# One AdaLN block on eight cores: f16 folds, own-group planes in turn through banks 4 to 7, and the engine queues laid out anew

## The chip, the cores and the metric

The kernel runs as one program on all 8 cores of one Trainium2 chip. Each core works on its own half of one sequence and writes its own part of the output; no core waits for another. The metric is the device time of the slowest core in microseconds (us). Five engines of a core matter here: TensorE (PE in the rows, its weight loads PEld), VectorE (DVE), ScalarE (ACT), GpSimd (POOL) and SyncE (SP), which starts the transfers.

## The reference

```python
mod = (_silu(L0_c) @ L0_wmod).reshape(B, 6, 1, -1)          # sa, ca, ga, sb, cb, gb
h = _layernorm(x) * (1 + ca) + sa                            # x: 4 x 1024 x 128
x_in, x_skip = silu(h @ W1 + b1), silu(h @ W2 + b2)          # 128 -> 512
z = sigmoid(x_in @ Wz + bz);  h_tilde = x_in @ Wh + bh       # 512 -> 512, the two large products
hs = associative_scan(a = 1 - z, b = z * h_tilde)            # along the sequence
x = x + ga * ((x_skip + hs) @ Wo + bo)                       # 512 -> 128
h = _layernorm(x) * (1 + cb) + sb
x_attn = _layernorm(h, ln_g, ln_b) @ attn_w + attn_b + h
y = gelu(x_attn @ w1[e] + b1[e]) @ w2[e] + b2[e]             # expert e of 8, by position
x = x + gb * gelu(y @ next_w + next_b)
```

ga and gb are held away from zero by a sign and a maximum. All arrays are float32.

## The kernel before, in words

A core takes two slots of 256 tokens in front of its own (the "front", 512 columns; they only feed the state of the scan) and two slots of its own (512 columns). Channels lie on the 128 partitions, so the hidden width of 512 is J = 4 planes, and tokens lie along the columns. The own columns are split into three parts (`PARTS`): part 0 of 256 columns, parts 1 and 2 of 128 each. `GROUPS` is the front as group 0 and the three parts as groups 1 to 3.

Large products are made to near float32 precision from float16 halves: a weight and a value are split into hi and lo, and a product is three matmuls, hi*hi, lo*hi, hi*lo (`product`, L872, L873, L876). For the gate (Wz) and the hidden value (Wh) a plane of a group is 4 blocks of 3 matmuls. Weights are scaled by 64 in the split (`split_hi` L300 on POOL, L380 on ACT, `split_lo` L534 on DVE); 1/64 is taken back later. Small matrices are multiplied in float32.

The stages in order, each named by its function:

- Front end: statistics and normalisation on DVE, `transpose_n1` (L886) to channels on partitions, `turned1_high` (L389, ACT), `turned1_full` and `turned1_low` (L580, L585, DVE), W1 planes (`front_planes_high` L895, `front_planes_low` L902 and L905), `gate_front` (L938, L942) for the gate of the front, `modulation_rows` and `shift_through_attention` (L1120, L1121, L1126) between its blocks, then `own_planes`, `skip_planes` and `hidden_front` (the hidden value of the front, four planes j = 0 to 3 of 2.6 us).
- `keep_busy` (L881) multiplies zeros where TensorE would otherwise sit still near the start.
- In `hidden_front`, `mean_of_attention` runs ahead of plane 2, and plane 3 waits for `s_wa_ready` to be 2, since its bank held that mean. DVE raises it (L785) only after `driven(0, 0)` and `scanned(0, 0)` (L599, L617). `driven` makes b = z * h_tilde from a bank, `scanned` the scan.
- Own groups: for each a `gate_plane` and `hidden_plane` for j = 0 to 3, ACT's `gate_planes` (L422 z, L424 a), DVE's `driven`, `scanned`, `summed` (L625, adds the skip part), `mixed_high` (L435, ACT) and `mixed_low` (L319, POOL) for the halves of the sum, then `output_block` (L1001, L1004, L1008).
- `own_low` (L313, POOL) makes xin_lo of the own columns, four instructions; group 1's first gate plane waits for all four.
- Tail, per part: residual, layer norm 2, layer norm 3 with attention (L1024, L1032, L679, L1042), the expert's first matrix (`expand_high`, `expand_low` L1057, L1058, L1065), gelu (L450), and `contract` (L1085) with `folded` = w2 @ next_w, which `fold` (L1071) multiplies out in float32. Then gelu, gate and residual (`residual2` L708), and the store.

The order of every engine's queue is written out by hand; waits are semaphores. Nothing is moved by a scheduler. Lines in the rows are those of this kernel.

Of the kernel before, what the change touches and what calls it, by code (L numbers as in the profile page):

```python
# [48 lines left out]
WHOLE = ("wa", "wn", "dn0", "dn1")  # L49
# [31 lines left out]
def build_program():  # L81
# [9 lines left out]
    rows_d = dram_in("rows", [1, ROWS * D])  # L91
# [3 lines left out]
    with ExitStack() as ctx:  # L95
# [17 lines left out]
        down_bank = (bank[0], bank[4], bank[0])  # L113
# [6 lines left out]
        rows = sb("rows_sb", [P, ROWS * D])  # L120
        bo_rows, ab_rows = rows[:, R_BO * D:(R_BO + 1) * D], rows[:, R_AB * D:(R_AB + 1) * D]
# [15 lines left out]
        lb_wide, mean_weights = sb("lb_wide", [P, P]), sb("mean_weights", [P, P])  # L137
# [30 lines left out]
        ab_part, h2_biased = sb("ab_part", [P, D]), sb("h2_biased", [P, PT, D])  # L168
# [21 lines left out]
        s_lb_wide, s_lb_psum, s_ab = sem("s_lb_wide"), sem("s_lb_psum"), sem("s_ab")  # L190
# [73 lines left out]
        def _(sp):  # L264
# [21 lines left out]
            sp.dma_start(rows[:], rows_d.broadcast_to([P, ROWS * D])).then_inc(s_rows_in, 16)  # L286
# [9 lines left out]
        def _(pool):  # L296
            def split_hi(n, blocks):
                for i in blocks:
                    pool.wait_ge(s_raw[n][i * PIECES.get(n, 1) // J], 16)
# [982 lines left out]
```

## Time and profile before

| | |
|---|---|
| median of 3 runs | 82.35 us (82.06 to 82.39) |
| the profiled execution, its own time | 82.41 us |
| span of its slowest core (core 1), first to last instruction | 80.9 us |
| spans of the other seven | 79.2 to 80.6 us |
| granted TensorE clock of core 1 | 1.000 of full speed |
| PE busy | 73.7 us, 91% of the span |
| DVE, ACT, POOL busy | 56.3, 46.4, 23.2 us |

Times in the rows are measured from the first instruction of the core's span. Some 1.5 us of the execution's time lie around the span. A matmul's row shows a pipelined duration (0.38 us for 512 columns of f16), while matmuls that follow each other start 0.22 us apart; the chain of work that ended last counts the spacing.

### The profile page before, as it was taken

What the parts mean: (1) busy time and instruction counts of PE and PEld (TensorE: products, weight loads), DVE (VectorE), ACT (ScalarE), POOL (GpSimd) and SP (SyncE); (2) the same over time, 40 slices, a digit from 0 to 9 for tenths busy, and PEclk for the clock granted to TensorE, in tenths of its full rate; (3) what the DMA queues carried; (4) which work ended last, traced back from release to release, by engine and by line L of the source; (5) the groups of instructions that cost most, each with busy time, mean ns of one, the idle gap of its engine ahead of it and who ended that gap; (6) DMA issues with size and microseconds to landing.
All of it is one profiled execution on the core that took longest, in us unless ns stands there. A gap on an engine that the chain in (4) does not pass through costs nothing.

```text
span 80.9 us, 2040 instructions; the slowest of 8 cores (79.2 to 80.9 us)
## 1 busy us (share of the span) xinstructions
PE 73.7 (91%) x602; PEld 51.3 (63%) x602; DVE 56.3 (70%) x159; ACT 46.4 (57%) x104; POOL 23.2 (29%) x41
## 2 busy tenths in 40 slices
PE   0999459999999999999999999999999999989950
PEld 0363324446464444454468898999999999669940
DVE  2077773979969987019999908998899998752330
ACT  3312226996330899999954740378357812884940
POOL 5015363950300000992000000335426602740000
PEclk9999999999999999999999999999999999999999
DMA  0747899987541000000000000000000000000022
GB/s 0 227 122 161 225 366 326 253 262 173 202 188 44 0 0 4 0 0 0 0 8 0 0 0 0 0 4 8 0 0 12 0 0 0 0 12 0 4 69 61
DMA packets 3035, 5.52 MB, mean 68 GB/s; under 512 B 336, under 2 KB 976, under 8 KB 3024
## 3 DMA queue, kind: packets, MB, share of 16 engines
q1 hardware_dynamic: 2880, 5.33, 22.7%
q8 instruction: 5, 0.08, 0.4%
q10 hardware_dynamic: 144, 0.07, 0.3%
q14 instruction: 6, 0.05, 0.2%
HBM read 5.13 MB, written 0.26 MB: 67 GB/s over the span
## 4 chain that ended last, share of the span: by engine, by line
PE 82%; DMA 8%; DVE 2%; issue 2%; ACT 1%; SPq 1%; POOL 1%; DVEq 0%; ACTq 0%; POOLq 0%
PE bank L872 15%; PE bank L873 15%; PE bank L876 15%; PE bank L938 9%; DMA w_raw<-w 8%; PE bank L1085 5%; PE bank L942 4%; PE bank L1071 2%; PE bank L1004 2%; PE bank L1032 2%; PE bank L1001 1%; PE bank L1057 1%; PE bank L905 1%; PE bank L1065 1%; PE bank L1058 1%
## 5 line engine op out<-in xcount | busy, mean ns | idle before, releaser
L876 PE MATMUL bank<-xin_lo,wh_hi 128*128 128x128 f16 (+2 forms) x64 | 15.9, 272 | 0.0
L872 PE MATMUL bank<-xin_hi,wh_hi 128*128 128x128 f16 (+2 forms) x64 | 15.9, 272 | 0.0
L873 PE MATMUL bank<-xin_hi,wh_lo 128*128 128x128 f16 (+2 forms) x64 | 15.9, 272 | 0.0
L599 DVE SCALAR_TENSOR_TENSOR bb<-bank,bh,z 128x128 f32<-128x128 f32 (+2 forms) x16 | 7.4, 465 | 6.2 <-ACT z L422 4.2
L307 POOL TENSOR_TENSOR rstd<-var_eps,minus_half 128x2 f32<-128x2 f32 (+1 forms) x10 | 6.6, 661 | 12.9 <-DVE var_eps L553 12.9
L422 ACT ACTIVATE z<-bank,lead_sb 128x128 f32<-128x128 f32 (+2 forms) x16 | 7.5, 472 | 4.3 <-PE bank L876 4.2
L872 PE MATMUL bank<-xin_hi,wz_hi 128*128 128x128 f16 (+1 forms) x48 | 9.8, 237 | 0.0
L876 PE MATMUL bank<-xin_lo,wz_hi 128*128 128x128 f16 (+1 forms) x48 | 9.8, 237 | 0.0
L873 PE MATMUL bank<-xin_hi,wz_lo 128*128 128x128 f16 (+1 forms) x48 | 9.8, 237 | 0.0
L319 POOL TENSOR_TENSOR s_lo<-wh_raw,s_hi 128x256 f16<-128x256 f32 (+1 forms) x7 | 4.4, 622 | 18.2 <-ACT s_hi L435 18.2
L313 POOL TENSOR_TENSOR xin_lo<-hs,xin_hi 128x512 f16<-128x512 f32 x4 | 4.5, 1158 | 11.6 <-ACT xin_hi L412 11.6
L881 PE MATMUL bank<-zeros 128*128 128x512 f16 x14 | 6.1, 581 | 1.9 <-DVE zeros L742 1.9
L876 PEld LDWEIGHTS bank<-xin_lo,wh_hi 128*128 128x128 f16 x64 | 6.3, 98 | 2.1
L424 ACT ACTIVATE a<-bank,minus_bz 128x128 f32<-128x128 f32 (+2 forms) x16 | 7.6, 473 | 0.0
L873 PEld LDWEIGHTS bank<-xin_hi,wh_lo 128*128 128x128 f16 x64 | 6.3, 98 | 2.0
L872 PEld LDWEIGHTS bank<-xin_hi,wh_hi 128*128 128x128 f16 x64 | 6.3, 98 | 2.0
L435 ACT ACTIVATE s_hi<-wh_raw 128x256 f16<-128x256 f32 (+1 forms) x8 | 2.9, 363 | 6.4 <-DVE wh_raw L625 6.4
L938 PE MATMUL bank<-xin_hi,wz_hi 128*128 128x512 f16 x16 | 6.1, 379 | 0.0
L938 PE MATMUL bank<-xin_hi,wz_lo 128*128 128x512 f16 x16 | 6.1, 379 | 0.0
L617 DVE TENSOR_TENSOR_SCAN hs<-a,bb 128x512 f32<-128x512 f32 x4 | 4.9, 1225 | 0.7 <-DVE bb L599 0.7
L625 DVE SCALAR_TENSOR_TENSOR wh_raw<-hs,skip 128x128 f32<-128x128 f32 (+1 forms) x12 | 4.8, 410 | 0.3 <-DVE hs L617 0.2
L389 ACT ACTIVATE xm_hi<-bank,shift,scale 128x256 f16<-128x256 f32 (+1 forms) x3 | 1.9, 635 | 5.4 <-PE bank L886 5.4
(140 smaller groups left out, 178.2 us busy)
## 6 DMA issues: line engine op xcount, KB each, us to landing
wz_raw<-wz SPq DMA_DIRECT2D x4, 256.0 KB, 7.3
wh_raw<-wh SPq DMA_DIRECT2D x2, 512.0 KB, 10.0
w_raw<-w SPq DMA_DIRECT2D x2, 256.0 KB, 6.6
up_raw<-up SPq DMA_DIRECT2D x2, 256.0 KB, 13.1
dn_raw<-dn SPq DMA_DIRECT2D x2, 256.0 KB, 12.9
mid_sb<-mid SPq DMA_DIRECT2D x1, 384.0 KB, 8.7
lead_sb<-lead SPq DMA_DIRECT2D x1, 271.5 KB, 3.3
lead_sb<-own SPq DMA_DIRECT2D x1, 256.0 KB, 7.0
```

Of the source, the lines that this page charges most:

```text
L307: nc.gpsimd.tensor_tensor(rstd[n][:, at], var_eps[n][:, at], minus_half[:, 0:len(tiles)], ALU.pow).then_inc(s_rstd[n], 1)
L313: nc.gpsimd.tensor_tensor(xin_lo[:, j, N:], xin_plane(1, j), xin_hi[:, j, N:], ALU.subtract).then_inc(s_xin_lo1, 1)
L422: nc.scalar.activation(z[:, j, at], gate_bank(grp, j), ACT.Sigmoid, scale=UNSCALE, bias=cols[:, C_BZ + j:C_BZ + j + 1]).then_inc(s_z, 1)
L424: nc.scalar.activation(a[:, j, at], gate_bank(grp, j), ACT.Sigmoid, scale=-UNSCALE, bias=minus_bz[:, j:j + 1]).then_inc(s_a, 1)
L599: nc.vector.scalar_tensor_tensor(out=bb[:, j, at], in0=hidden_bank(grp, j), scalar=bh64[:, j:j + 1], in1=z[:, j, at], op0=ALU.add, op1=ALU ...
L617: nc.vector.tensor_tensor_scan(hs[:, j, GROUPS[grp]], a[:, j, at], bb[:, j, at], state, ALU.mult, ALU.add).then_inc(s_scan, 1)
L625: nc.vector.scalar_tensor_tensor(out=out[:, j, part_cols(p)], in0=hs[:, j, GROUPS[p + 1]], scalar=UNSCALE, in1=skip[:, j, part_cols(p)], o ...
L872: nc.tensor.matmul(psum, w_hi[n][:, block, w_cols], v_hi, start=first, stop=False)
L873: nc.tensor.matmul(psum, w_lo[n][:, block, w_cols], v_hi, start=False, stop=False)
L876: return nc.tensor.matmul(psum, w_hi[n][:, block, w_cols], v_lo, start=False, stop=final)
L881: nc.tensor.matmul(psum[:], zeros[:, 0:P], zeros[:], start=True, stop=True)
L938: nc.tensor.matmul(bank[4 + j][:], w["wz"][:, i, plane(j)], xin_hi[:, i, 0:N], start=i == 0 and w is w_hi, stop=False)
```

## The change

It does these things.

1. The folds w2 @ next_w are made of f16 halves, three matmuls a block instead of one in float32. For that next_w, w2 of both experts are split too: ten new instructions, five hi on POOL (`split_hi_whole`) and five lo on DVE; of them up0 and up1 (the experts' w1) are moved, hi from ACT to POOL, lo on DVE from behind the front's scans to ahead of them.
2. The bias of the attention (attn_b and the part from ln_b) becomes a column, added where xa is read from its bank, instead of a row that POOL adds to h2 (`biased` L328). `lb_wide` on POOL and one 128x128 float32 matmul become a 128x1 one.
3. `turned1_full` of the first two turns goes from DVE to ACT. TensorE turns set 1 before the W1 planes of set 0, and all four W1-lo matmuls run ahead of the wait for xm_lo.
4. In all own groups wz planes go to banks 4 and 5 and wh planes to banks 6 and 7 in turn, so that a plane waits for the reader of the plane two before it. Groups' gate, hidden and output planes are interleaved on TensorE, and the queues of ACT, DVE and POOL follow.
5. `next_bias_product` moves into `mean_of_attention`, its column is made on DVE just ahead of what was L785; plane 3 of `hidden_front` now waits for `s_next_bias` as well.
6. Part 2's contraction has a bank of its own (7), and the last `mixed_low` on DVE goes to POOL.

```diff
-WHOLE = ("wa", "wn", "dn0", "dn1")
+WHOLE = ("wa",)
...
-        down_bank = (bank[0], bank[4], bank[0])
+        down_bank = (bank[0], bank[4], bank[7])
...
         def gate_bank(grp, j):
-            return (bank[4 + j % 2] if grp == 1 else bank[4 + j])[:, 0:GROUPS[grp].stop - GROUPS[grp].start]
+            return (bank[4 + j % 2] if grp else bank[4 + j])[:, 0:GROUPS[grp].stop - GROUPS[grp].start]
 
         def hidden_bank(grp, j):
-            return (bank[j] if grp == 0 else bank[6 + j % 2] if grp == 1 else bank[4 + j]
-                    )[:, 0:GROUPS[grp].stop - GROUPS[grp].start]
+            return (bank[6 + j % 2] if grp else bank[j])[:, 0:GROUPS[grp].stop - GROUPS[grp].start]
...
+            def split_hi_whole(n):
+                pool.wait_ge(s_raw[n][0], 16)
+                nc.gpsimd.tensor_scalar(w_hi[n][:], raw[n][:], WSCALE, 1.0, ALU.mult, ALU.mult).then_inc(s_w_hi[n], 1)
...
             rsqrt(1, 2, X_SETS[2])
             rsqrt(1, 3, X_SETS[3])
+            pool.wait_ge(s_xm_lo, 3)
+            for n in ("up0", "up1", "wn", "dn0", "dn1"):
+                split_hi_whole(n)
             own_low()
...
             for k in range(2):
                 turned1_high(k)
+                turned1_full(k)
             front_planes()
...
-            gate_planes(0)
-            for n in ("up0", "up1"):
-                split_hi(n)
...
-            turned1_full(0)
             turned1_low(0)
             split_lo("w1")
-            turned1_full(1)
             turned1_low(1)
...
             gate_rows()
             gate_residual1()
-            attention_bias()
+            for n in ("up0", "up1", "wn", "dn0", "dn1"):
+                split_lo(n)
             dve.wait_ge(s_bias, 2)
             driven(0, 0)
             scanned(0, 0)
+            next_bias_column()
             dve.wait_ge(s_wa_mean, 1)
             nc.vector.tensor_tensor(raw["wa"][:, 0], raw["wa"][:, 0], bank[3][:, 0:D], ALU.subtract).then_inc(s_wa_ready, 1)
             for j in range(1, J):
                 driven(0, j)
                 scanned(0, j)
-            for n in ("up0", "up1"):
-                split_lo(n)
             split_lo("wo", wo_gated)
...
                     if j == 2:
                         mean_of_attention()
                     if j == 3:
+                        pe.wait_ge(s_next_bias, 1)
                         pe.wait_ge(s_wa_ready, 2)
...
             def gate_plane(grp, j):
...
+                pe.wait_ge(s_a, J * grp + j - 1)
+                if grp == 1 and j == 0:
+                    pe.wait_ge(s_xin_lo1, J)
...
             def hidden_plane(grp, j):
                 if grp == 1 and j < 2:
                     pe.wait_ge(s_a, J)
-                elif grp == 1:
-                    pe.wait_ge(s_b, J + j - 1)
                 else:
-                    pe.wait_ge(s_a, J * grp + j + 1)
+                    pe.wait_ge(s_b, J * grp + j - 1)
...
+            def fold(e, j):
...
+                at, n = folded_bank[e][:, plane(j)], f"dn{e}"
+                nc.tensor.matmul(at, w_hi[n][:, 0, plane(j)], w_hi["wn"][:, 0], start=j == 0, stop=False)
+                nc.tensor.matmul(at, w_lo[n][:, 0, plane(j)], w_hi["wn"][:, 0], start=False, stop=False)
+                mm = nc.tensor.matmul(at, w_hi[n][:, 0, plane(j)], w_lo["wn"][:, 0], start=False, stop=j == J - 1)
...
-            for j in range(J):
-                gate_plane(1, j)
-            for j in range(J):
-                hidden_plane(1, j)
...
+            gate_plane(1, 0)
+            gate_plane(1, 1)
+            hidden_plane(1, 0)
+            hidden_plane(1, 1)
+            gate_plane(1, 2)
+            gate_plane(1, 3)
+            hidden_plane(1, 2)
+            hidden_plane(1, 3)
+            gate_plane(2, 0)
+            hidden_plane(2, 0)
+            output_block(0, 0)
```

TensorE's queue at the front end, before: fillers of zeros, the turns of set 0, one filler, the W1-hi matmuls of set 0, the turns of set 1, two fillers, W1-hi of set 1, and then W1-lo (w_lo) and x-lo (xm_lo) in turn.

```order
L881 MATMUL bank<-zeros 128x512 x3
L886 MATMUL bank<-ident,n 128x128 x2
L881 MATMUL bank<-zeros 128x512
L895 MATMUL bank<-xm_hi,w_hi 128x256 x4
L886 MATMUL bank<-ident,n 128x128 x2
L881 MATMUL bank<-zeros 128x512 x2
L895 MATMUL bank<-xm_hi,w_hi 128x256 x4
L902 MATMUL bank<-xm_hi,w_lo 128x512
L905 MATMUL bank<-xm_lo,w_hi 128x512
```

The same place in the changed kernel.

```order
L899 MATMUL bank<-zeros 128x512 x3
L904 MATMUL bank<-ident,n 128x128 x2
L899 MATMUL bank<-zeros 128x512
L904 MATMUL bank<-ident,n 128x128 x2
L899 MATMUL bank<-zeros 128x512
L913 MATMUL bank<-xm_hi,w_hi 128x256 x4
L899 MATMUL bank<-zeros 128x512
L913 MATMUL bank<-xm_hi,w_hi 128x256 x4
L920 MATMUL bank<-xm_hi,w_lo 128x512 x4
L923 MATMUL bank<-xm_lo,w_hi 128x512 x4
```

The turns of set 1 moved ahead of set 0's W1 matmuls, and the four w_lo matmuls stand ahead of the first that needs xm_lo.

DVE's queue from the making of xg (the residual's input, just before the front's scans) on, before:

```order
L735 TENSOR_TENSOR xg<-lead_sb,rows_sb 128x128 x4
L740 TENSOR_TENSOR rows_sb<-rows_sb,ab_part 128x128
L599 SCALAR_TENSOR_TENSOR bb<-bank,bh,z 128x512
L617 SCALAR_TENSOR_TENSOR hs<-a,bb 128x512
L785 TENSOR_TENSOR mid_sb<-mid_sb,bank 128x128
```

The same place in the changed kernel; L799 is what was L785, the one TensorE's plane 3 waits for.

```order
L754 TENSOR_TENSOR xg<-lead_sb,bo_rows 128x128 x4
L562 SCALAR_TENSOR_TENSOR up_lo<-up_raw,up_hi 128x512 x2
L562 SCALAR_TENSOR_TENSOR wn_lo<-mid_sb,wn_hi 128x128
L562 SCALAR_TENSOR_TENSOR dn_lo<-dn_raw,dn_hi 128x512 x2
L632 SCALAR_TENSOR_TENSOR bb<-bank,bh,z 128x512
L649 SCALAR_TENSOR_TENSOR hs<-a,bb 128x512
L721 TENSOR_SCALAR next_bias<-bank,lead_sb 128x2
L799 TENSOR_TENSOR mid_sb<-mid_sb,bank 128x128
```

Five splits now stand ahead of the front's first `driven`, and the bias column ahead of L799.

POOL's queue from the last column broadcast to `own_low` (xin_lo), before:

```order
L333 TENSOR_SCALAR lb_wide<-ones,lead_sb 128x128
L307 TENSOR_TENSOR rstd<-var_eps,minus_half 128x2 x2
L313 TENSOR_TENSOR xin_lo<-hs,xin_hi 128x512 x4
L319 TENSOR_TENSOR s_lo<-wh_raw,s_hi 128x256 x4
```

The same place in the changed kernel:

```order
L327 TENSOR_SCALAR silu_wide<-ones,silu_c 128x128
L310 TENSOR_TENSOR rstd<-var_eps,minus_half 128x2 x2
L304 TENSOR_SCALAR up_hi<-up_raw 128x512 x2
L304 TENSOR_SCALAR wn_hi<-mid_sb 128x128
L304 TENSOR_SCALAR dn_hi<-dn_raw 128x512 x2
L316 TENSOR_TENSOR xin_lo<-hs,xin_hi 128x512 x4
L322 TENSOR_TENSOR s_lo<-wh_raw,s_hi 128x256 x4
```

Five hi splits came in ahead of `own_low`, and the broadcast of ln_b is gone.

## Rows read from the trace of the kernel before

**Rows 1.** The page: busy time (us, share, instructions), then the chain by engine

```profile
PE 73.7 (91%) x602; PEld 51.3 (63%) x602; DVE 56.3 (70%) x159; ACT 46.4 (57%) x104; POOL 23.2 (29%) x41
...
PE 82%; DMA 8%; DVE 2%; issue 2%; ACT 1%; SPq 1%; POOL 1%; DVEq 0%; ACTq 0%; POOLq 0%
```

**Rows 2.** Core 1 by stretches: length, busy time of each engine, granted clock, DMA

```profile
41.50:60.00 18.50, 18.50 (x242) 17.31 (x241) 15.51 (x35) 8.32 (x25) 3.45 (x5) 1.00 0.00 1
60.00:69.50 9.50, 9.46 (x124) 8.92 (x122) 9.25 (x41) 5.38 (x15) 4.26 (x8) 1.00 0.01 3
```

**Rows 3.** Timeline, front end, all engines: start us, us, engine, line, instruction

```profile
7.92 0.57 ACT L389 ACTIVATE xm_hi<-bank,shift,scale 128x256 f16<-128x256 f32 x1 [1.38 <-PE bank L886]
9.15 0.60 PE L895 MATMUL bank<-xm_hi,w_hi 128*128 128x256 f16 x4 [1.04 <-POOL w_hi L300]
9.24 0.43 DVE L585 TENSOR_TENSOR xm_lo<-xm,xm_hi 128x256 f16<-128x256 f32 x1
10.64 1.25 POOL L300 TENSOR_SCALAR wz_hi<-wz_raw 128x512 f16<-128x512 f32 x2 [1.78 <-DMA wz_raw<-wz]
12.31 0.38 PE L905 MATMUL bank<-xm_lo,w_hi 128*128 128x512 f16 x1 [0.73 <-DVE xm_lo L585]
12.78 0.69 ACT L396 ACTIVATE xin_hi<-bank,lead_sb 128x512 f16<-128x512 f32 x1 [2.16 <-PE bank L905]
13.82 0.38 PE L938 MATMUL bank<-xin_hi,wz_hi 128*128 128x512 f16 x1
```

**Rows 4.** Timeline of core 5, POOL's splits beside DVE's

```profile
13.18 1.87 POOL L300 TENSOR_SCALAR wz_hi<-wz_raw 128x512 f16<-128x512 f32 x2 [1.25 <-DMA wz_raw<-wz]
...
12.87 0.69 DVE L589 TENSOR_TENSOR xin_lo<-xin,xin_hi 128x512 f16<-128x512 f32 x1 [0.39 <-ACT xin L396]
13.48 1.10 DVE L534 SCALAR_TENSOR_TENSOR wz_lo<-wz_raw,wz_hi 128x512 f16<-128x512 f32 x1
14.49 1.09 DVE L589 TENSOR_TENSOR xin_lo<-xin,xin_hi 128x512 f16<-128x512 f32 x1
```

**Rows 5.** Timeline of core 1, DVE, POOL and TensorE from 25 to 49 us

```profile
25.78 2.49 DVE L534 SCALAR_TENSOR_TENSOR wh_lo<-wh_raw,wh_hi 128x512 f16<-128x512 f32 x4
29.86 0.69 DVE L729 TENSOR_TENSOR wo_raw<-wo_raw,gates 128x512 f32<-128x512 f32 x1 [0.17 <-DVE gates L722]
30.86 0.90 DVE L735 TENSOR_TENSOR xg<-lead_sb,rows_sb 128x128 f32<-128x128 f32 x4
32.49 2.27 POOL L313 TENSOR_TENSOR xin_lo<-hs,xin_hi 128x512 f16<-128x512 f32 x2 [11.57 <-ACT xin_hi L412]
36.11 0.75 DVE L599 SCALAR_TENSOR_TENSOR bb<-bank,bh,z 128x512 f32<-128x512 f32 x1 [4.15 <-ACT z L422]
38.18 0.26 DVE L785 TENSOR_TENSOR mid_sb<-mid_sb,bank 128x128 f32<-128x128 f32 x1
38.87 0.38 PE L872 MATMUL bank<-xin_hi,wh_hi 128*128 128x512 f16 x1
41.46 0.27 PE L872 MATMUL bank<-xin_hi,wz_hi 128*128 128x256 f16 x1
48.43 0.48 DVE L599 SCALAR_TENSOR_TENSOR bb<-bank,bh,z 128x256 f32<-128x256 f32 x1 [1.93 <-PE bank L876]
```

**Rows 6.** The chain that ended last: start us, us, what

```profile
19.81 0.12 PE bank L1121 x2
19.92 0.33 PE bank L1126 x2
...
64.17 0.11 PE bank L1004 x2
...
67.52 0.89 PE bank L1071 x8
```

**Rows 7.** Timeline of core 1, the tail's last pieces

```profile
69.51 0.27 PE L1057 MATMUL bank<-xa_hi,up_hi 128*128 128x256 f16 x1
77.60 0.39 PE L1085 MATMUL bank<-xin,folded 128*128 128x128 f32 x2
```

More of the change, by code:

```diff
@@ L60 @@
 C_NB = C_EB2 + POSTS
-COLS = C_NB + 1
-R_BO, R_AB = 0, 1
-ROWS = 2
+C_AB = C_NB + 1
+COLS = C_AB + 1
 LEAD_TILES = TILES // 2
@@ L228, in width, with part_of @@
             return len(PARTS[p]) * P
+        def part_of(i):
+            return [p for p in range(len(PARTS)) if i in PARTS[p]][0]
         def expert(p):
@@ L929, in mean_of_attention @@
                                  ).then_inc(s_wa_mean, 1)
+                nc.tensor.matmul(bank[3][:, D:D + POSTS], raw["wn"][:, 0], cols[:, C_EB2:C_EB2 + POSTS], start=True, stop=True
+                                 ).then_inc(s_next_bias_psum, 1)
             def gate_front(i):
@@ L1099, in turn_x1 @@
                     nc.tensor.transpose(next_bank[p][:, at:at + P], x1[:, i], ident[:])
-            def next_bias_product():
-                pe.wait_ge(s_w_lo["wo"], 1)
-                pe.wait_ge(s_b, J)
-                nc.tensor.matmul(bank[3][:, 0:POSTS], raw["wn"][:, 0], cols[:, C_EB2:C_EB2 + POSTS], start=True, stop=True
-                                 ).then_inc(s_next_bias_psum, 1)
             def modulation():
@@ L1180, in _ @@
-            attention(0)
-            fold(0, range(1, 2))
-            for j in range(2, 4):
-                output_block(2, j)
-            fold(0, range(2, J))
-            pe.wait_ge(s_b, J * LAST + 2 * J)
-            fold(1, range(2))
+            gate_plane(1, 0)
[7 more added lines that the diff above has]
+            gate_plane(2, 0)
@@ L1187, in _ @@
+            turn_h2(0)
+            hidden_plane(3, 2)
+            output_block(1, 0)
+            output_block(1, 1)
+            output_block(1, 2)
+            output_block(1, 3)
+            gate_plane(3, 3)
+            attention(0)
+            hidden_plane(3, 3)
+            residual_start()
+            fold(0, 0)
+            fold(0, 1)
+            output_block(2, 0)
             attention_turn(0)
-            fold(1, range(2, 3))
+            fold(0, 2)
+            output_block(2, 1)
@@ L1189, in _ @@
+            output_block(2, 2)
+            fold(0, 3)
             turn_h2(1)
-            fold(1, range(3, J))
+            output_block(2, 3)
             expand_high(0, 0)
             expand_low(0, 0)
+            fold(1, 0)
+            fold(1, 1)
+            fold(1, 2)
             attention(1)
+            fold(1, 3)
             expand_high(0, 1)
+            contract(0, 0)
             expand_low(0, 1)
+            attention_turn(1)
             turn_h2(2)
-            attention_turn(1)
+            contract(0, 1)
```

451 lines of the change are left out of this document (229 added, 222 removed).

## The prediction, on record before the changed kernel ran

> **What bounds the kernel now.** I read the page first, then the stretches of core 1, the chain, and the timeline of the places the change touches. TensorE is busy for 73.7 of 80.9 us and the chain that ended last is 82% TensorE's [rows 1]. From 41.5 to 60 us it has no gap at all, and from 60 to 69.5 it is busy for 9.46 of 9.50 us at full granted clock; DVE is second with 9.25 of 9.50 there [rows 2]. So the time is TensorE's queue: how soon it starts in earnest, what it holds, and where it stands still. It starts late: it waits 1.04 us for W1's hi half, then 0.73 us for xm_lo, and the first gate matmul starts at 13.82 [rows 3]. After 69.51 it works through part 0, 1 and 2 until 77.60 + 0.39 = 77.99 [rows 7]. That tail holds 12 f16 matmuls of 256 columns (1.3 us), 24 of 128 (1.35), 8 float32 passes of 256 columns and 16 of 128 for the contractions (1.76 and 1.78) and 11 small passes (1.2): 7.4 us at the spacing of the chain's rows, 0.11 us for a float32 pass of 128 columns and 0.056 for an f16 one [rows 6]. 8.5 us pass, so 1.1 us of the tail is waiting. Everything else must be bought by removing work from TensorE, or lost by making it wait.
>
> **The front end (a gain of 1.27 us).** ACT makes xm_hi of set 0 at 7.92 in 0.57 us [rows 3]. With each ACT piece at 0.57, xm of set 0 is there at 9.1, xm_hi of set 1 (its turns now need not wait for W1) at 9.6, xm of set 1 at 10.2. DVE only subtracts (0.43 us [rows 3]) and splits W1; xm_lo of set 1 is there at 10.8. TensorE: W1-hi of set 0 at 9.15 as before (W1's landing is not touched), 0.44 us, one filler of 0.22, W1-hi of set 1 until 10.25, four w_lo matmuls until 11.1, and then xm_lo is there. The first plane closes at 11.1 + 0.38, where it closed at 12.31 + 0.38. ACT's xin_hi then starts at 11.57 instead of 12.78 and is done at 12.26. The gate also needs wz_lo of block 0: POOL makes wz_hi from 10.64 to 11.89, and DVE's split comes behind it at 11.9 and takes 0.6. So gate_front starts at 12.55 instead of 13.82: 1.27 us. Bounds: 1.5 if DVE does not queue behind POOL there, 0.9 if set 1 is later than I have it. What covered xm_lo's wait is now 0.86 us of w_lo matmuls.
>
> **Smaller TensorE work (0.21 and 0.44).** The float32 128x128 matmul of ln_b (0.33 us) becomes one of a single column, of which the chain has two passes at 0.12 [rows 6]: 0.21 less. A fold block costs 0.22 (0.89 for eight passes, four blocks), three f16 matmuls of 128 columns 3 x 0.056 = 0.17 [rows 6]: eight blocks, 1.78 against 1.34, 0.44 less. next_bias_product (two columns, 0.12 by the same row) only moves. The front is thus 1.27 + 0.21 = 1.48 us earlier when `hidden_front` starts.
>
> **DVE and POOL share something (a loss of 2.5).** This is the term that decides. On core 5 POOL's two splits (0.62 each when alone, 1.25 for two in rows 3) took 1.87 us beside DVE's work, and DVE's next instructions with two SBUF operands started 1.01 us apart and took 1.09 to 1.10, where four such take 2.49 [rows 4, 5]: they take turns, and a DVE and a POOL instruction of 0.60 and 0.62 together cost 1.01. The Trainium skill (SBUF — State Buffer, "Who interferes with whom") states that a DVE instruction with two SBUF inputs and a GpSimd instruction that reads SBUF lock each other out for the whole instruction. By that rule in full a pair would cost 1.22, not 1.01.
>
> The change puts ten splits exactly there. DVE's four wh_lo start at 25.78 - 1.48 = 24.3. POOL is released at that moment for up_hi, wn_hi, dn_hi. Taking turns costs DVE three times 0.41 us, less a little for the small wn: +1.1. xg starts 5.08 us after wh_lo now [rows 5], so at 24.3 + 5.1 + 1.1 = 30.5, and is nearly done (0.90 us for four) when own_low starts, at 32.49 - 1.48 = 31.0, since ACT's planes have moved with TensorE. From 31.0 on the shared thing has to carry 0.2 of xg, the splits up_lo, wn_lo, dn_lo (4 x 0.60 + 0.2 = 2.6) and four own_low of 1.13 (2.27 for two [rows 5]), 4.5: until 38.3 without any overlap, 37.5 with the 0.2 a pair that core 5 saved. DVE waited 4.15 us for ACT's z before its first `driven` at 36.11 [rows 5]; that cover, to 34.6 after the shift, holds the 2.6 us of splits alone, and is used up by POOL. So `driven(0, 0)` starts at 37.5. The instruction that lets TensorE into plane 3 ends 38.18 + 0.26 - 36.11 = 2.33 us behind it, plus 0.2 for the bias column: 40.0. TensorE comes there at 38.87 - 1.48 + 0.12 = 37.5 [rows 5]. It stands still for 2.5 us. Queued behind that wait are plane 3, and then every own group. Bounds: nothing (DVE is let first each time, 34.6 + 2.5 = 37.1) and 3.3 (38.3, no overlap).
>
> xin_lo is no problem: own_low ends by 37, and group 1, at 41.46 now, is not before 42.6.
>
> **The own groups (nothing).** The total of TensorE's work is the same. The waits on a and b of the plane two before have cover: TensorE takes 12 x 0.056 = 0.67 us for a plane of 128 columns, 1.34 for two, and ACT, which has two pieces a plane to make, is busy for only 5.38 of 9.50 us [rows 2]. If that cover went, each of the 16 planes would show a wait of a few tenths.
>
> **The tail (a gain of 0.8).** DVE is the second busiest from 60 us on, and its group 1 starts at 48.43, 6.97 us behind the end of hidden_front (41.46), because four gate planes run ahead of the first hidden plane [rows 5]; 6.97 us is five planes of 12 matmuls of 256 columns, 1.3 us each, and the way to DVE. Now two do: three planes, some 4 us. That is 3 us more room for DVE ahead of part 0; it also loses a mixed_low. I expect 0.8 of the 1.1 us of waiting in the tail back; bounds 0 and 1.1.
>
> **The sum.** -1.27 - 0.21 + 2.5 - 0.44 - 0.8 = -0.2. The profiled execution took 82.41 us, 0.06 above the median of the three runs; 82.41 - 0.2 = 82.2. Half a per cent, 0.4 us, is what a measurement of this kernel can tell from no change, so this is no change.
>
> **The rivals.**
> *DVE is not held up.* If POOL is the one that waits (own_low has until 42 us, the hi splits have nothing behind them that is late), DVE does its splits in its old gap, TensorE finds plane 3 open, and the time is 82.41 - 1.27 - 0.21 - 0.44 - 0.8 = 79.7. For it: DVE's queue is back to back, and POOL's pieces are the ones that have to come in between. Against: core 5, where both waited in turn. Chance 0.27.
> *Turns without overlap, slower.* own_low keeps DVE out for its whole 1.13 us each time and nothing overlaps: driven at 38.3 or later, a wait of 3.3 us, and little of the tail's waiting returned since DVE starts group 1 late (0.3): 82.41 - 1.27 - 0.21 + 3.3 - 0.44 - 0.3 = 83.5. It decides from a wait of about 3 us on. This is what the skill's rule of whole-instruction locks (SBUF — State Buffer, same section) would do. Chance 0.15.
> *The clock falls in the stall.* TensorE has had no stall over 1.04 us since it began, and its granted clock is 1.00 throughout [rows 2, 3]. If the 2.5 us take it to 1.2 GHz, matmuls are twice as long for a while; if as much work as fits the stall, 2.5 us, ran at half speed, it would add 2.5: 84.7. Chance 0.05.
> *The banks in turn make TensorE wait.* A wait of 0.1 in each of 16 planes adds 1.6: 83.8. Against: the cover above. Chance 0.06.
>
> **How the numbers follow.** My forecast, a stall of 2 to 3 us that eats the front's gain, has 0.47; around 82.2 its own spread is about 0.6 us (81.5 to 82.9), so of it 0.17 is faster by over 0.5%, 0.24 within, 0.06 slower. Faster in all 0.27 + 0.17 = 0.44, rounded to 0.45; within 0.26; slower 0.06 + 0.15 + 0.05 + 0.03 = 0.29, the rest of the bank case within. The bounds together reach from 79.2 to 84.2. The range of 8 in 10 is 79.7 to 83.4: it takes in the first rival and most of the second.
>
> **What would show it.** Right: the first gate matmul at about 12.55; the DVE's wh_lo at a spacing near 1.0; a wait of TensorE of 2 to 3 us in front of plane 3 of hidden_front, released by DVE, the largest in the list of waits; DVE's up_lo and dn_lo each over 1 us; the folds at 0.17 a block; less than 0.5 us of waiting after the first expand. Wrong: no wait at plane 3 (the first rival), a granted clock below 1.00 after it (the third), or several waits of PE for ACT a or DVE b in the own groups (the fourth). The prediction fails most easily on who wins the turns between DVE and POOL, next on the front's 1.27, which rests on ACT having xm in time.

## The result: 86.8 us, 5.4% slower

| | before | changed |
|---|---|---|
| median time | 82.25 us (82.06 to 82.39, 4 runs) | 86.78 us (86.47 to 86.98, 4 runs) |
| ratio, 95% interval | | 1.054 (1.050 to 1.058) |
| profiled execution, span of its slowest core | 82.41, 80.9 us (core 1) | 86.98, 85.4 us (core 3) |
| mean granted clock of that core | 1.000 | 0.960 |

I had forecast 82.2, with a range of 79.7 to 83.4. Some executions lie in a slower state, so no time above 90 us is used, of the experiment xg first only the two of six executions without cores at a mean clock near 0.90, and a ratio leaves out every execution that was over 1.5% above the fastest of its kernel or had one die (cores 0 to 3, or 4 to 7) over 1% longer than the other at a lower clock, while a median does not.

The page of the changed kernel, its busy time and two rows of its 40 slices (a slice is 2.1 us, a digit tenths of busy time, or of full clock).

```profile
PE 75.7 (89%) x610; PEld 51.6 (60%) x610; DVE 62.2 (73%) x158; ACT 46.6 (55%) x104; POOL 25.7 (30%) x43
...
PE   1994898999999999994099999999999999999960
...
PEclk9999569999999999999956999999999999999999
```

TensorE has one hole (slices 19 and 20), and its granted clock falls twice: in the front end, and right behind the hole. The waits of TensorE in the changed kernel, core 3 (us in total, times, longest):

```profile
PE bank L890 <- DVE mid_sb L799: 3.2, 1, 3.2
PE bank L899 <- DVE zeros L756: 1.9, 1, 1.9
PE bank L904 <- DVE n L602: 1.4, 3, 0.6
PE bank L958 <- ACT xin_hi L395: 0.3, 1, 0.3
```

The first is the wait in front of plane 3 that the prediction named. The timeline of core 3 around it, VectorE, POOL and TensorE, answers to [rows 5]:

```profile
25.98 3.40 DVE L562 SCALAR_TENSOR_TENSOR wh_lo<-wh_raw,wh_hi 128x512 f16<-128x512 f32 x4
29.31 0.63 DVE L787 TENSOR_SCALAR mid_sb<-mid_sb,lead_sb 128x128 f32<-128x128 f32 x1
29.85 0.61 DVE L788 TENSOR_SCALAR minus_bz<-lead_sb 128x4 f32<-128x4 f32 x1
32.77 4.72 DVE L754 TENSOR_TENSOR xg<-lead_sb,bo_rows 128x128 f32<-128x128 f32 x4
37.41 1.28 DVE L562 SCALAR_TENSOR_TENSOR up_lo<-up_raw,up_hi 128x512 f16<-128x512 f32 x2
38.82 1.28 DVE L562 SCALAR_TENSOR_TENSOR dn_lo<-dn_raw,dn_hi 128x512 f16<-128x512 f32 x2
40.02 0.74 DVE L632 SCALAR_TENSOR_TENSOR bb<-bank,bh,z 128x512 f32<-128x512 f32 x1
42.19 0.28 DVE L799 TENSOR_TENSOR mid_sb<-mid_sb,bank 128x128 f32<-128x128 f32 x1
...
26.28 1.87 POOL L304 TENSOR_SCALAR up_hi<-up_raw 128x512 f16<-128x512 f32 x2 [5.36 <-DVE xm_lo L614]
28.82 1.62 POOL L304 TENSOR_SCALAR dn_hi<-dn_raw 128x512 f16<-128x512 f32 x2
32.69 4.65 POOL L316 TENSOR_TENSOR xin_lo<-hs,xin_hi 128x512 f16<-128x512 f32 x4 [2.25 <-ACT xin_hi L411]
...
36.26 0.38 PE L946 MATMUL bank<-mid_sb,mean_weights 128*128 128x128 f32 x2
42.61 0.38 PE L890 MATMUL bank<-xin_hi,wh_hi 128*128 128x512 f16 x1 [3.24 <-DVE mid_sb L799]
46.89 0.27 PE L890 MATMUL bank<-xin_hi,wz_hi 128*128 128x256 f16 x1
```

Three groups of VectorE's stand longer where a POOL group runs beside them: wh_lo 3.40 us where it was 2.49, the small L787 and L788 0.63 and 0.61 us where they were 0.28 and 0.17, and xg 4.72 where it was 0.90 [rows 5]: its four small pieces take as long as the four pieces of own_low beside them (4.65). The splits behind it run at their own 0.6 us, since POOL has finished. TensorE stands still until 42.61, and plane 3 then takes 4.28 us (to 46.89) where it took 2.59 [rows 5]. The stretches of the same core say why (length, busy time of each engine, then the granted clock and DMA):

```profile
40.00:42.00 2.00, 0.00 (x0) 0.00 (x0) 1.83 (x3) 0.76 (x2) 0.00 (x0) 1.00 0.00 0
42.00:44.00 2.00, 1.39 (x4) 0.53 (x5) 1.83 (x5) 0.00 (x0) 0.00 (x0) 0.72 0.00 0
44.00:46.00 2.00, 2.00 (x6) 0.76 (x5) 1.83 (x3) 0.00 (x0) 0.00 (x0) 0.50 0.03 8
46.00:48.00 2.00, 2.00 (x15) 1.35 (x14) 1.32 (x2) 0.00 (x0) 0.00 (x0) 0.93 0.00 0
```

0.50 is 1.2 GHz instead of 2.4. It happened on all eight cores of this execution. Slowest core against slowest core, by the starts of three matmuls:

| stretch | before (core 1) | changed (core 3) | difference |
|---|---|---|---|
| to the first gate matmul | 13.82 | 14.10 | +0.28 |
| from there to the first own gate matmul | 27.64 | 32.79 | +5.15 |
| from there to the end of the span | 39.44 | 38.5 | -0.9 |

### The profile page after: what moved, and what is told of

It is laid out like the page before. It is cut to its first block, busy times and chain, and to the rows that moved or that the text cites. A ratio compares the mean times of both kernels' runs of the same rounds, so it can differ in the third digit from the quotient of the medians.

```text
span 85.4 us, 2106 instructions; the slowest of 8 cores (83.4 to 85.4 us)
## 1 busy us (share of the span) xinstructions
PE 75.7 (89%) x610; PEld 51.6 (60%) x610; DVE 62.2 (73%) x158; ACT 46.6 (55%) x104; POOL 25.7 (30%) x43
## 4 chain that ended last, share of the span: by engine, by line
PE 75%; DVE 12%; DMA 4%; issue 3%; ACT 1%; POOL 1%; DVEq 0%; ACTq 0%; POOLq 0%
PE bank L890 13%; PE bank L894 13%; PE bank L891 13%; PE bank L958 8%; PE bank L1101 5%; DVE xg L754 4%; PE bank L962 4%; DMA lead_sb<-lead 4%; PE bank L913 2%; PE bank L1015 2%; DVE dn_lo L562 1%; DVE up_lo L562 1%; PE bank L1012 1%; PE bank L920 1%; PE bank L1043 1%
## 5 line engine op out<-in xcount | busy, mean ns | idle before, releaser
L890 PE MATMUL bank<-xin_hi,wh_hi 128*128 128x128 f16 (+2 forms) x64 | 16.8, 281 | 3.2 <-DVE mid_sb L799 3.2
L894 PE MATMUL bank<-xin_lo,wh_hi 128*128 128x128 f16 (+2 forms) x64 | 17.0, 284 | 0.0
L891 PE MATMUL bank<-xin_hi,wh_lo 128*128 128x128 f16 (+2 forms) x64 | 16.9, 283 | 0.0
L1101 PE MATMUL bank<-xin,folded 128*128 128x128 f32 (+1 forms) x24 | 5.1, 322 | 0.0
L618 DVE TENSOR_TENSOR xin_lo<-xin,xin_hi 128x512 f16<-128x512 f32 x4 | 2.7, 685 | 3.1 <-ACT xin L395 3.1
L890 PEld LDWEIGHTS bank<-xin_hi,wz_hi 128*128 128x128 f16 x48 | 4.7, 98 | 0.3
```

What stands on the lines that cost most here:

```text
L890: nc.tensor.matmul(psum, w_hi[n][:, block, w_cols], v_hi, start=first, stop=False)
L891: nc.tensor.matmul(psum, w_lo[n][:, block, w_cols], v_hi, start=False, stop=False)
L894: return nc.tensor.matmul(psum, w_hi[n][:, block, w_cols], v_lo, start=False, stop=final)
L1101: mm = nc.tensor.matmul(down_bank[p][:, 0:width(p)], folded[expert(p)][:, j], up[:, j, part_cols(p)], start=j == 0, stop=j == J - 1)
```

## The experiments

An execution gives each core's span and mean clock. In most kernels some executions have a core, or two or three, at a mean clock of 0.974 to 0.980; in the kernels that keep the clock at plane 3 every such core of a profiled execution had lost it in the front end, as core 3 above did. That core is usually the slowest and sets the time. A fall at plane 3 gives the same mean (0.98), so in the changed kernel, xg first and four in stall the mean alone does not say where the clock fell. The table gives, beside the median time, the median span of the cores at full clock (0.985 or more), and how many cores were below. "Gate to own" is the second stretch of the table above, "own to end" the third, on core 0 of the profiled execution (with a range where its cores differ).

| kernel | wait at plane 3 | gate to own | own to end | cores at full clock | fallen cores | median time (runs) | ratio (95%) |
|---|---|---|---|---|---|---|---|
| before | 0 | 27.6 | 39.4 | 80.0 | 18 of 192 | 82.4 (24) | |
| changed | 3.2 | 32.7 | 38.7 | 82.2 | 30 of 32 | 86.8 (4) | 1.054 (1.050 to 1.058) |
| POOL waits | 0 | 29.0 | 38.5 | 79.8 | 5 of 80 | 82.8 (10) | 1.003 (0.998 to 1.008) |
| stall filled | 0.2 | 31.2 | 38.7 | 82.0 | 3 of 48 | 84.5 (6) | 1.019 (1.012 to 1.027) |
| mean in bank 5 | 0 | 27.7 | 39.7 | 79.9 | 5 of 80 | 82.5 (10) | 1.000 (0.996 to 1.004) |
| splits behind | 0 | 27.8 to 28.1 | 38.9 | 79.0 | 8 of 80 | 82.2 (10) | 0.992 (0.986 to 0.998) |
| lo behind | 0.64 | 28.5 | 38.9 | 79.8 | 7 of 80 | 82.8 (10) | 0.995 (0.990 to 1.000) |
| up lo ahead | 1.85 | 29.7 | 38.6 | 80.5 | 8 of 80 | 82.9 (10) | 1.001 (0.997 to 1.005) |
| four in stall, cores 4 to 7 | 2.38 | 31.1 or 32.8 | 38.5 to 38.6 | 81.9 | 8 of 24 | 86.0 (6, set by cores 0 to 3, see below) | |
| xg first | 3.26 | 31.1 to 33.6 | 38.6 | 81.8 | 10 of 16 | 86.8, 87.1 (2) | |
| front alone | 0 | 27.6 | 39.4 | 79.5 | 9 of 72 | 82.6 (9) | 0.999 (0.994 to 1.004) |
| front as before | 0 | 27.8 | 39.2 | 79.8 | 13 of 80 | 82.1 (10) | 0.996 (0.993 to 0.999) |
| front filled | 0 | 27.9 | 38.9 | 79.4 | 0 of 96 | 81.9 (12) | 0.993 (0.989 to 0.997) |
| fewer fillers | 0 | 27.8 | 38.9 | 79.2 | 1 of 48 | 81.3 (6) | 0.987 (0.981 to 0.992) |

### What made VectorE late: POOL waits

```diff
             for n in ("up0", "up1", "wn", "dn0", "dn1"):
                 split_hi_whole(n)
+            pool.wait_ge(s_w_lo["dn1"], 1)
             own_low()
```

> Changed kernel, one wait more: POOL starts own_low only when VectorE's last split (dn1_lo) is made. Theory A (VectorE was held up by taking turns with own_low, and the 3.2 us stall of TensorE at plane 3 and the 1.7 us of half clock behind it follow from that): xg takes 0.9 instead of 4.7 us, driven(0,0) starts at about 36.4 instead of 40.0, no wait over 0.3 us at plane 3, granted clock 1.0 after it, time 86.8 - 4.9 = 81.9, up to 82.6 if own_low, now late, makes the first own gate plane wait a little. Theory B (VectorE has simply too much work ahead of its first driven): driven(0,0) comes at 39 or later, the stall stays above 2 us, the time above 85.

VectorE and POOL in this kernel, core 7 of its profiled execution:

```profile
32.94 0.90 DVE L755 TENSOR_TENSOR xg<-lead_sb,bo_rows 128x128 f32<-128x128 f32 x4
33.76 1.29 DVE L563 SCALAR_TENSOR_TENSOR up_lo<-up_raw,up_hi 128x512 f16<-128x512 f32 x2
36.49 0.75 DVE L633 SCALAR_TENSOR_TENSOR bb<-bank,bh,z 128x512 f32<-128x512 f32 x1
37.41 1.49 DVE L650 TENSOR_TENSOR_SCAN hs<-a,bb 128x512 f32<-128x512 f32 x1 [0.17 <-DVE bb L633]
40.04 2.01 DVE L650 TENSOR_TENSOR_SCAN hs<-a,bb 128x512 f32<-128x512 f32 x1 [0.17 <-DVE bb L633]
...
36.66 6.34 POOL L316 TENSOR_TENSOR xin_lo<-hs,xin_hi 128x512 f16<-128x512 f32 x4 [6.04 <-DVE dn_lo L563]
...
43.15 0.27 PE L891 MATMUL bank<-xin_hi,wz_hi 128*128 128x256 f16 x1 [1.02 <-POOL xin_lo L316]
```

All five splits still stand ahead of the scans, yet `driven(0, 0)` starts at 36.49: the amount of VectorE's work did not make it late (theory B falls). TensorE no longer waits at plane 3, and the clock stays behind it. It waits 1.0 us at the first own gate plane for own_low, which now meets the scans and takes 6.34 us: this time POOL is the one that is held up most. The expectation had left 0.7 for that, up to 82.6; the time is 82.8.

### How the two share: xg first

```diff
+            pool.wait_ge(s_xg, PT)
             own_low()
```

> Changed kernel with one wait more: own_low starts when VectorE has made xg, so that it meets the five lo splits (0.6 us each) instead of xg (0.2 us each). Theory G (a VectorE and a POOL instruction that meet cost nearly the sum of both; the small xg pieces were cheap partners, and the splits are dear ones): own_low takes about 6 us instead of 4.65, driven(0,0) starts at 39.5 to 40, the stall stays at about 3 us, and the time at 86.5 or so. Theory H (a POOL piece of 1.1 us hides a VectorE piece of any size, only VectorE waits its turn once for each): own_low stays at 4.7 us, the splits end with it, driven(0,0) at 39.0, stall 2.2, time 1 us lower.

Core 0 of this kernel:

```profile
30.40 0.90 DVE L755 TENSOR_TENSOR xg<-lead_sb,bo_rows 128x128 f32<-128x128 f32 x4
31.21 2.25 DVE L563 SCALAR_TENSOR_TENSOR up_lo<-up_raw,up_hi 128x512 f16<-128x512 f32 x2
33.39 1.24 DVE L563 SCALAR_TENSOR_TENSOR wn_lo<-mid_sb,wn_hi 128x128 f16<-128x128 f32 x1
34.55 3.21 DVE L563 SCALAR_TENSOR_TENSOR dn_lo<-dn_raw,dn_hi 128x512 f16<-128x512 f32 x2
37.68 0.74 DVE L633 SCALAR_TENSOR_TENSOR bb<-bank,bh,z 128x512 f32<-128x512 f32 x1
...
31.51 5.70 POOL L316 TENSOR_TENSOR xin_lo<-hs,xin_hi 128x512 f16<-128x512 f32 x4 [3.43 <-DVE xg L755]
```

Theory G holds, and TensorE waits 3.26 us. From the start of xg to `driven(0, 0)` pass 7.28 us, in the changed kernel 7.25: this other pairing does not help, and the sum of both queues accounts for both. Own_low takes 5.70 instead of 4.65 because its partners are 0.6 us long instead of 0.2. The Trainium skill (SBUF — State Buffer, "Who interferes with whom") says that a VectorE instruction with two SBUF inputs contends with a GpSimd instruction that reads SBUF, and that the ports they share are locked for the whole instruction. These rows bear the taking of turns out, with a little overlap: alone, xg, the splits and four own_low pieces are 0.9 + 2.6 + 4.5 = 8.0 us, and 7.3 passed.

### What the late VectorE costs: mean in bank 5

```diff
-                    if j == 2:
+                    if j == 3:
+                        pe.wait_ge(s_a, 2)
                         mean_of_attention()      # into bank 5 instead of 3
-                    if j == 3:
-                        pe.wait_ge(s_next_bias, 1)
-                        pe.wait_ge(s_wa_ready, 2)
...
+                if grp == 1 and j == 1:
+                    pe.wait_ge(s_next_bias, 1)
+                    pe.wait_ge(s_wa_ready, 2)
```

> Changed kernel with the mean of attn_w and the bias product in bank 5 (free once ACT has read gate plane 1), made in front of plane 3 of hidden_front; the wait for VectorE stands in front of gate_plane(1, 1) instead of plane 3. VectorE stays as late as it is (driven(0,0) near 40). Theory A (only TensorE's wait at plane 3 made the lateness cost): no wait over 0.3 us at plane 3, a wait of at most 0.7 at gate_plane(1, 1), time 81.9 to 82.6. Theory D (the late VectorE costs by itself, since every own group hangs on it): the wait moves to the own groups, the time stays above 84.

With VectorE as late as in the changed kernel (`driven(0, 0)` at 38.41 on core 0), TensorE has no gap at plane 3 and none at `gate_plane(1, 1)`, and the cores stand at 79.9 instead of 83.6. Nearly the whole loss is this one wait and what follows it. A part of D is true too: own to end is 39.7, 1.0 us longer than in the changed kernel. ACT's s_hi waits for VectorE's sum, the a behind it in ACT's queue comes late, and TensorE waits for that a (core 0):

```profile
50.89 0.42 ACT L437 ACTIVATE s_hi<-wh_raw 128x256 f16<-128x256 f32 x1 [3.35 <-DVE wh_raw L657]
51.21 0.46 ACT L426 ACTIVATE a<-bank,minus_bz 128x256 f32<-128x256 f32 x1
51.81 0.22 PE L890 MATMUL bank<-xin_hi,wz_hi 128*128 128x128 f16 x1 [0.71 <-ACT a L426]
```

So with the banks in turn TensorE does wait once VectorE is late and TensorE is not. No run takes the banks in turn out, so that they alone bring this wait is argued.

### What the clock costs, and from what wait on

```diff
                     if j == 3:
+                        pe.wait_ge(s_a, 1)
+                        keep_busy(bank[4], 14)
                         pe.wait_ge(s_next_bias, 1)
```

> Changed kernel, with 14 matmuls of zeros (about 3.0 us) into bank 4 in front of the wait at plane 3 of hidden_front. VectorE and POOL are as they were, so the wait for VectorE keeps its end. Theory A (the idle TensorE lost its clock, and the 1.7 us behind the stall are that): plane 3 opens at the same time as in the changed kernel, granted clock 1.0 from there on, plane 3 takes 2.6 instead of 4.3 us, time 86.8 - 1.7 = 85.1. Theory C (the clock falls from something else, or its fall costs nothing at the end because slack behind it takes it up): 86.8, or the clock falls all the same.

Plane 3 opens as late as before, and the clock stays (core 3):

```profile
38.00:40.00 2.00, 2.00 (x11) 0.90 (x10) 1.83 (x3) 1.05 (x2) 0.00 (x0) 1.00 0.00 0
40.00:42.00 2.00, 1.77 (x10) 0.62 (x8) 1.83 (x5) 0.00 (x0) 0.00 (x0) 1.00 0.00 0
```

Full-clock cores stand at 82.0 where the changed kernel's 30 fallen ones stand at 83.6: the clock is worth 1.6 us. It can be more: on cores 4 and 6 of xg first (mean 0.956) the half clock around the wait's end lasts from 40 us until past 46 and gate to own takes 33.6 us instead of the 31.1 of cores that kept it, 2.5 us. In two of the changed kernel's four executions the slowest core has that mean too. Against the splits behind (79.0) 3.0 us of stall remain. The time is 84.5, 0.6 below the expectation, and lies between two sorts of runs: the three with a fallen core took 85.2 to 85.4, the three without 83.6 to 83.8.

Next, shorter waits. In the first, all lo splits stand behind the scans and POOL's hi splits stay ahead; in the second only up0's and up1's lo splits are ahead; the third is the changed kernel with four zeros at the wait instead of 14, and with two more matmuls of zeros in the front end (those of fewer fillers below).

```diff
             gate_residual1()
-            for n in ("up0", "up1", "wn", "dn0", "dn1"):
-                split_lo(n)
...
                 scanned(0, j)
+            for n in ("up0", "up1", "wn", "dn0", "dn1"):
+                split_lo(n)
             split_lo("wo", wo_gated)
```

> Changed kernel with VectorE's five lo splits behind the front's scans and POOL's hi splits left in front of own_low. Theory A: wh_lo stays at 3.4 us, xg still meets own_low and takes 4.7 us, so driven(0,0) starts at 37.4 instead of 40.0 and TensorE waits 0.7 to 0.9 us at plane 3: 82.2 + 0.8 = 83.0 with the granted clock kept at 1.0 behind the wait, and 84 or more if so short a wait already takes the clock. If the lo splits and not the turns with own_low were the cost, the time is that of the kernel with both behind, 82.2, without a wait.

> The kernel with the lo splits behind, but the two for up0 and up1 ahead of the front's scans again (1.2 us of VectorE). That is a wait at plane 3 between the 0.64 us that kept the clock and the 3.2 us that lost it: driven(0,0) at 38.7, a wait of 1.8 to 1.9 us. If the clock stays at 1.0, cores stand at 79.8 + 1.2 = 81.0 and the time at 83.5 to 84. If this wait already takes it, another 1.6 us is added: 82.6 for a core and 85 or more. That the clock falls at plane 3 with any wait is already excluded by 0.64.

> Changed kernel with VectorE and POOL as they are, four matmuls of zeros (0.86 us) in front of the wait at plane 3, so that TensorE sits still for 2.4 us instead of 3.2, and the front end's zeros as in the kernel with fewer fillers (four, two, one). It lies between the wait of 1.85 us that never took the clock and the 3.2 to 3.3 us that took it on most cores. If the idle stretch at the wait is what counts, and 2.4 us are short enough, no core shows less than 0.99, cores stand at 82.0 as with 14 zeros, the time is 83.6 to 83.9, and 2.4 us of stall remain unhealed. If 2.4 us are too long, cores stand at 83.6 and the time at 85 or more, with a mean clock of 0.98.

The waits came out nearly as worked out: 0.64 (0.7 to 0.9 expected), 1.85 and 2.38 us. With 0.64 and 1.85 the granted clock was 1.00 behind the wait on all eight cores of the profiled execution, and over all runs no more cores were fallen (7 and 8 of 80) than with the splits behind and no wait (8 of 80). Up lo ahead came out cheaper than expected: cores at 80.5 instead of 81.0, the time 82.9 instead of 83.5 to 84. With 2.38 the clock depended on the core, with the same wait. Cores 7 and 4 of one execution, the wait and the stretch behind it:

```profile
40.81 0.56 PE L890 MATMUL bank<-xin_hi,wh_hi 128*128 128x512 f16 x1 [2.38 <-DVE mid_sb L799]
42.00:44.00 2.00, 2.00 (x6) 0.76 (x5) 1.83 (x3) 0.00 (x0) 0.00 (x0) 0.50 0.00 0
...
40.87 0.38 PE L890 MATMUL bank<-xin_hi,wh_hi 128*128 128x512 f16 x1 [2.37 <-DVE mid_sb L799]
42.00:44.00 2.00, 2.00 (x14) 1.12 (x13) 1.83 (x3) 0.00 (x0) 0.00 (x0) 1.00 0.04 8
```

Cores 0 to 3 of this execution are another matter. All four lost the clock behind the wait, but they also show 0.81 from 54 to 62 us, in the own groups, where TensorE is busy throughout. Core 0 there:

```profile
56.00:58.00 2.00, 2.00 (x32) 1.98 (x31) 2.00 (x4) 0.89 (x3) 0.00 (x0) 0.81 0.03 8
```

No core of another profiled execution shows this in the own groups, and nothing here ties it to the wait; no run shows its cause. In all six executions cores 0 to 3 have lower means than cores 4 to 7 (0.963 to 0.968 or 0.979 to 0.988, against 0.976 to 0.980 or 0.995 to 1.000), and in five of the six the slowest core is one of them, so the 86.0 us holds this second loss too. So the price is read from cores 4 to 7: 8 of 24 fell, and they stand at 83.6 where the others stand at 81.9, 1.7 us. With the 14 at 0.963 to 0.968 on cores 0 to 3 that is 22 of 48 by the mean clock. Even at 3.26 us (xg first) six of 16 kept it. Since the slowest core is the time, a fall on some is nearly as dear as on all: the slowest of cores 4 to 7 has a median of 83.6, which with the 1.5 us around the span is an estimated 85.1 us, where 83.6 to 83.9 was expected without a fall.

### Placing the splits where they were: splits behind

The diff above, and on POOL:

```diff
-            pool.wait_ge(s_xm_lo, 3)
-            for n in ("up0", "up1", "wn", "dn0", "dn1"):
-                split_hi_whole(n)
             own_low()
+            for n in ("up0", "up1", "wn", "dn0", "dn1"):
+                split_hi_whole(n)
```

> Changed kernel with the five hi splits of POOL behind own_low and the five lo splits of VectorE behind the front's scans. Theory A: wh_lo takes 2.5 instead of 3.4 us, driven(0,0) starts when ACT's z is there (36.2), no wait at plane 3; what is left is 2.6 us of splits in front of VectorE's group 1, of which up to 0.5 may show: 81.9 to 82.4. If placing the splits is not the cause, above 85.

VectorE has its gap back, and TensorE no wait over 0.2 us behind the front end:

```profile
25.79 2.49 DVE L561 SCALAR_TENSOR_TENSOR wh_lo<-wh_raw,wh_hi 128x512 f16<-128x512 f32 x4
30.87 0.90 DVE L753 TENSOR_TENSOR xg<-lead_sb,bo_rows 128x128 f32<-128x128 f32 x4
36.12 0.75 DVE L631 SCALAR_TENSOR_TENSOR bb<-bank,bh,z 128x512 f32<-128x512 f32 x1 [4.35 <-ACT z L418]
```

The 4.6 us are gone, in the range that was expected, and the rest of the change is a gain: full-clock cores at 79.0 against 80.0. The time shows less of it, since in six of ten runs the slowest core is one that fell in the front end, at about 80.75.

### The front end

The first of these gives the kernel before the new front end alone, the second takes it out of the kernel with the splits behind (here as a diff of that one; ACT's and VectorE's `turned1_full` and the order of the W1-lo matmuls go with it):

```diff
             keep_busy(bank[0], 1)
-            transpose_n1(1)
-            keep_busy(bank[0], 1)
             front_planes_high(0)
-            keep_busy(bank[6], 1)
+            transpose_n1(1)
+            keep_busy(bank[6], 2)
             front_planes_high(1)
```

> The kernel before with the front-end part of the change alone (xm of sets 0 and 1 on ACT, the turns of set 1 ahead of the W1 planes of set 0, the four w_lo matmuls ahead of the wait for xm_lo). On record this part gains 1.27: 81.1. Theory F (1.27 was read on the one core whose W1 came late; on the others the first gate matmul starts at 12.6 to 12.9 before and 12.1 to 12.3 after, so the part is worth 0.5, and one core in some runs loses more than that to its clock): 81.9, from 81.7 to 82.6, with mean clocks of 0.98 on single cores.

> The kernel with the splits behind, with the front end of the kernel before. What is left of the change is the folds, the ln_b column, the own groups' banks and order, and the tail. On record these give 0.21 + 0.44 + 0.8 = 1.45: 82.4 - 1.45 = 80.9. By theory F the front part gives back 0.5 of the 1.4 that runs without a fallen clock show, so this one stands at 81.5.

The front part alone is worth 0.5 us on full-clock cores (80.0 to 79.5) and nothing in the time, 82.6 where 81.9 was expected: in seven of nine runs the slowest core is a fallen one. A fall costs 0.7 us in the old front end (80.7 against 80.0) and 1.7 in the new (81.2 against 79.5). With the old front end put back the cores go from 79.0 to 79.8, so on top of the rest the part is worth 0.8, and the time stays: 82.1, not the 81.5 expected, since in eight of ten runs the slowest core is a fallen one. Core 3 of the changed kernel, TensorE and its stretches:

```profile
7.08 0.56 PE L904 MATMUL bank<-ident,n 128*128 128x128 f32 x2 [0.63 <-DVE n L602]
8.31 0.30 PE L904 MATMUL bank<-ident,n 128*128 128x128 f32 x1 [0.45 <-DVE n L602]
8.89 0.45 PE L904 MATMUL bank<-ident,n 128*128 128x128 f32 x1 [0.28 <-DVE n L602]
...
8.00:10.00 2.00, 1.41 (x6) 0.82 (x7) 1.77 (x4) 1.32 (x4) 0.66 (x2) 0.69 0.72 115
10.00:12.00 2.00, 2.00 (x9) 1.19 (x8) 1.03 (x2) 0.46 (x1) 0.52 (x1) 0.50 0.89 297
```

Three waits of 0.63, 0.45 and 0.28 us, not long each, stand ahead of a fall that then covers W1's matmuls. They do not decide it alone: core 1 fell after 0.31, 0.45 and 0.29 us, and core 5 of the same execution waited 0.60, 0.45 and 0.33 at the same places and kept its clock there. Two experiments, both on the kernel with the splits behind, put zeros there:

```diff
-            keep_busy(bank[0], 3)
+            keep_busy(bank[0], 5)      # fewer fillers: 4
             transpose_n1(0)
-            keep_busy(bank[0], 1)
+            keep_busy(bank[0], 3)      # fewer fillers: 2
             transpose_n1(1)
-            keep_busy(bank[0], 1)
+            keep_busy(bank[0], 2)      # fewer fillers: 1
```

> The kernel with the splits behind, and more matmuls of zeros at the front end: five instead of three ahead of the first turns, three instead of one between the turns of set 0 and set 1, two instead of one behind them. Theory E (in each run of the kernel with the splits behind in which some core shows a mean clock of 0.976 to 0.979, that core is the slowest and its span 80.5 to 81.3 instead of 79.1 to 79.5, because its clock fell at 8 to 12 us after short waits): no core shows it any more, every run is near 81.0, median 81.0 to 81.3 instead of 82.2. If the fall has another cause than TensorE's waits there, it stays in most runs and the median stays near 82.2.

> The kernel with the splits behind and fewer matmuls of zeros at the front end: four ahead of the first turns, two between the turns and one behind (two more than in the changed kernel; the filled one had five more). The filled kernel had no core with a fallen clock in 12 runs, but its cores stood at a median of 79.4 instead of 79.0. If two more are enough, no core shows 0.98 and cores stand at 79.1 to 79.2: time 81.6, 0.2 to 0.3 below the filled one. If not, some runs have a core at 80.7 and 0.98 again, and the median is near 82.0.

Theory E holds for five more: no core of 96 fell, where the seven kernels with the new front end, its zeros unchanged and no fall at plane 3 have 45 of 520 together. With two more it was one of 48, where that share would give four: likely a help, but not shown by so few. Five cost 0.4 us of every core (79.0 to 79.4), two 0.2. The median of the first, 81.9, is above the 81.0 to 81.3 expected: half its runs have a slowest core of 80.5 to 81.2 at full clock, whose cause is open (W1's transfer comes late on single cores, [rows 3], but such a run was not profiled). The second beats both kernels: 81.3 us, 1.3% under before (0.8 to 1.9%).

## Why the prediction was wrong

The place and the mechanism of the main term held; its size, and the consequence of it, did not.

- **Front end, -1.27: wrong.** The slowest core got to its first gate matmul 0.28 later. The working took core 1's 13.82 [rows 3], whose W1 was late; on the other cores not fallen the first gate matmul went from 11.98 to 12.94 before to 12.04 to 12.59 after. The step is worth 0.5 to 0.8, and the slowest core of the changed kernel lost more than that to a clock that had fallen.
- **ln_b column, -0.21: 0.08.** The pair of passes took 0.31 us to the next matmul and takes 0.23, measured on core 0; a single column costs little less than 128.
- **Stall, +2.5: 3.24.** Turns were right. From own_low's start to `driven(0, 0)` I had 6.5 us and 7.3 passed, since I had xg nearly done when own_low starts. It was not, since the small L787 and L788 took 0.63 and 0.61 us beside POOL where they took 0.28 and 0.17; I had counted turns for wh_lo alone. The missing front gain moved TensorE and VectorE together.
- **The clock, rated 0.05 as a rival: it came,** on 30 of 32 cores, for 1.6 us and up to 2.5. This is the step that failed most: I priced the stall at its own length, although I had written that nothing in the trace of before stood still for longer than 1.04 us. No row spoke for the clock's surviving 2.5 us, and the experiments show that at 2.38 us eight of 24 cores lose it, or 22 of 48 with those that also ran at 0.81, and at 3.24 us 30 of 32; with eight cores one loss is enough. The Trainium skill (TensorE: Matmul & The Clock Gate, "HAM oscillation — how this bites in real kernels") describes idle gaps that throttle TensorE to 1.2 GHz; the 0.50 rows behind the wait agree.
- **Folds, own groups and tail, -0.44 - 0.8: -0.9.** A fold block takes 0.17 us as worked out. Of what is left, 0.14 is next_bias moved ahead (L948 at 36.48, the next matmul at 36.62), which leaves 0.3 to 0.4 of the 0.8. Even that may come from the stall, in which the other engines got ahead: with the splits behind own to end is only 0.5 shorter than before, no more than the folds and next_bias, though five splits then stand in VectorE's way, and over the table it is 38.6 to 38.7 where plane 3 opens 1.85 us late or later, and 38.9 in the kernels with the lo splits behind and the own groups of the change, where it opens 0.64 us late or on time (front as before stands at 39.2). So no run shows the gain of the tail by itself. No wait for a or b shows in the own groups; that rival needs TensorE early and VectorE late, as with the mean in bank 5.

The sum with the measured terms is +0.28 - 0.08 + 3.24 + 0.14 + 1.7 - 0.9 = +4.4; span against span is +4.5.

## What to carry to other kernels

Before moving POOL work beside VectorE work, add up both queues over the stretch, the small instructions too, and see whether the sum fits the gap; what POOL does "for free" was paid by VectorE here, and with POOL waits by POOL itself. A wait of TensorE that is longer than those that kept the clock here (1.85 us) is priced at its length and at what the half clock behind it costs (1.6 to 2.5 us here), and the slowest of eight cores takes the bad case. Read a gain on the cores that are usual, not on the one that happened to be slowest.

## What had not been expected of the hardware

- Same kernel, same wait of 2.38 us, different clock: 1.00 on core 4, 0.50 for the next stretch on core 7.
- Three waits of 0.28 to 0.63 us near the start go with a fall worth 1.7 us on single cores (8 of 80), though one core had such waits and kept its clock; five more matmuls of zeros ended it (0 of 96).
- Four VectorE instructions of 0.2 us beside four POOL ones of 1.1 took 4.72 us instead of 0.90.
